# Attention kernel: four steps instead of three between scores and weighing, and projections cut into halves

**Profiler page.** The page is one execution under the profiler, slowest core; times in us unless marked ns, Lnnn a source line. Parts: engine busy times, 40 slices in busy tenths (PEclk is TensorE's granted clock), DMA queues, the critical chain, the costliest instruction groups (busy, mean ns, idle before and its releaser), DMA issues. The chain is left out here.

```text
span 3652.9 us, 49865 instructions
## 1 busy us (share of the span) xinstructions
PE 3375.3 (92%) x16274; PEld 2691.8 (74%) x16274; DVE 1941.1 (53%) x3088; ACT 1706.4 (47%) x2243; POOL 1939.7 (53%) x1158
## 2 busy tenths in 40 slices
PE   1799999999999999999999489999999999999997
PEld 0576776767767677677676278888888888888886
DVE  1367666675676666756667444433444334443443
ACT  1367565675675756756757433322333223332232
POOL 0377676685776767757868534343343433434331
PEclk9999999999999999999999789999999999999999
DMA  4454454452544544535434411111111111111110
GB/s 129 97 122 113 97 137 94 98 131 72 127 110 97 129 94 98 131 83 126 109 94 99 139 49 41 41 40 40 32 40 40 40 40 32 40 40 41 40 32 17
DMA packets 127098, 290.30 MB, mean 79 GB/s; under 512 B 33968, under 2 KB 58800, under 8 KB 125816
## 3 DMA queue, kind: packets, MB, share of 16 engines
q1 hardware_dynamic: 121140, 268.85, 30.2%
q10 hardware_dynamic: 5776, 19.17, 2.0%
HBM read 163.52 MB, written 35.96 MB: 55 GB/s over the span
## 5 line engine op out<-in xcount | busy, mean ns | idle before, releaser
L478 POOL TENSOR_TENSOR p_lo<-probs,p_hi 120x900 fp32r<-120x900 f32 (+1 forms) x512 | 1090.0, 2144 | 449.7 <-ACT p_hi L551 417.0
L634 DVE CUSTOM_DVE_ANT_0 st<-st,bias 120x900 f32<-120x900 f32 x512 | 561.7, 1105 | 258.7 <-PE st L740 255.0
L649 DVE TENSOR_TENSOR probs<-st,bias 120x900 f32<-120x900 f32 (+1 forms) x512 | 556.1, 1091 | 264.0 <-PE st L767 217.0
L1124 ACT ACTIVATE g<-h_ps,b_col 128x360 f32<-128x360 f32 x320 | 179.9, 562 | 1022.6 <-PE h_ps L1305 1022.6
L548 ACT ACTIVATE probs<-probs 120x900 f32<-120x900 f32 (+1 forms) x512 | 485.9, 949 | 232.1 <-DVE probs L649 227.0
L1202 DVE TENSOR_TENSOR h_lo<-g,h_hi 128x360 fp32r<-128x360 f32 x320 | 192.3, 601 | 746.9 <-ACT h_hi L1129 746.9
L551 ACT ACTIVATE p_hi<-probs 120x900 fp32r<-120x900 f32 (+1 forms) x512 | 490.5, 958 | 49.2 <-ACT probs L548 3.0
L1305 PE MATMUL h_ps<-parts_hi,w_hi 128*128 128x360 f32 x1280 | 418.2, 327 | 4.9 <-issue 4.9
L1305 PE MATMUL h_ps<-parts_hi,w_lo 128*128 128x360 f32 x1280 | 419.1, 327 | 0.0
L1305 PE MATMUL h_ps<-parts_lo,w_hi 128*128 128x360 f32 x1280 | 416.8, 326 | 0.0
L968 POOL TENSOR_TENSOR res<-res,g_row 120x512 f32<-120x512 f32 x117 | 159.6, 1392 | 463.1 <-PE z_ps L1294 445.3
(11 more groups left out here) (99 smaller groups left out, 5393.0 us busy)
## 6 DMA issues: line engine op xcount, KB each, us to landing
bias<-skew SPq DMA_DIRECT2D x256, 210.9 KB, 4.8
w_qk<-qk_weights SPq DMA_DIRECT2D x64, 512.0 KB, 5.9
q_hi<-q_hi SPq DMA_DIRECT2D x128, 225.0 KB, 3.9
x_lo<-x_t SPq DMA_DIRECT2D x32, 450.0 KB, 5.4
k_hilo<-k_padded SPq DMA_DIRECT2D x64, 225.0 KB, 2.8
k_hi<-k_padded SPq DMA_DIRECT2D x64, 225.0 KB, 4.5
k_hilo<-qk_lo SPq DMA_DIRECT2D x64, 225.0 KB, 4.1
q_lom<-qk_lo SPq DMA_DIRECT2D x64, 225.0 KB, 4.2
```

The costliest lines, as they stand in the source:

```text
L478: nc.gpsimd.tensor_tensor(p_lo[0:m, s % LO_RING], probs[0:m, s % FULL_RING], p_hi[0:m, s % HI_RING].bitcast(F32), ALU.subtract).then_inc(l ...
L634: nc.vector.tensor_tensor_reduce(a, a, window(h, TILE, top), 1.0, -3e38, ALU.add, ALU.max, maxima[:, t:t + 1]).then_inc(maxed, 1)
L649: nc.vector.tensor_tensor(halves(probs[0:m, s % FULL_RING, :]), ring[HELD["S", s]][0:m, :, 0:HALF], window(h, m, top), ALU.add).then_inc(b ...
```

**Starting point.**

- time, median of 3 runs: 3655.17 us (3652.27 to 3659.44)
- the profiled execution: time, span: 3654.7 us, 3652.9 us
- PE busy over the span: 3375.3 us (92%)
- POOL, DVE, ACT busy: 1939.7, 1941.1, 1706.4 us
- one `p_lo` subtraction on POOL (120x900): 2144 ns, x512
- one bias addition on DVE (120x900): 1091 ns, x512
- one row maximum on DVE (120x900): 1105 ns, x512
- one exponential, one `p_hi` copy on ACT (120x900): 949 ns, 958 ns, x512 each

**Computes.**

```python
q = heads(x_seq @ w_q + b_q)
k = heads(x_seq @ w_k + b_k)
v = heads(x_seq @ w_v + b_v)
bias = (dist_bias[dist_idx] + dir_bias[dir_idx]).transpose(2, 0, 1)
scores = jnp.einsum('bhid,bhjd->bhij', q, k) / jnp.sqrt(jnp.float32(DK))
attn = jax.nn.softmax(scores + bias[None], axis=-1)
ctx = jnp.einsum('bhij,bhjd->bhid', attn, v)
```

**Modification.**

`LAG` goes from 3 to 4 and the `p_hi` ring from 4 to 5 buffers; the `p_lo` and `probs` rings keep 3. The first projection of head 0, made whole in step 0, becomes two halves in steps 0 and 1, the second one's halves move to steps 2 and 3, and in step 0 the half goes between the two passes of the scores. Head 0's maxima scores go one to a step at first. Head 7's halves go from steps 2, 3, 5, 6 to steps 3, 4, 5, 6. Some PSUM buffers are named by hand (`HELD`). The last step's maxima scores are computed for 60 rows in place of 120, so `q_hi` needs no padding, and the bias window is 1740 columns long in place of 1800.

```diff
+WINDOW_READ = (GRID + ROWS * (TILES - 1)) * GRID
...
-        FULL_RING, HI_RING, LO_RING = 3, 4, 3
+        FULL_RING, HI_RING, LO_RING = 3, 5, 3
...
-        bias = sb("bias", [TILE, BIAS_RING, WINDOW])
+        bias = sb("bias", [TILE, BIAS_RING, WINDOW_READ])
...
-        LAG = 3
-        PROJECT = {(0, 0): (0, 1, (0, 1)), (0, 1): (1, 1, (0,)), (0, 2): (1, 1, (1,)),
+        LAG = 4
+        PROJECT = {(0, 0): (0, 1, (0,)), (0, 1): (0, 1, (1,)), (0, 2): (1, 1, (0,)), (0, 3): (1, 1, (1,)),
...
-                   (7, 2): (0, 4, (0,)), (7, 3): (0, 4, (1,)), (7, 5): (1, 4, (0,)), (7, 6): (1, 4, (1,))}
-        FILLING = [((), (0,)), ((), (1,)), ((2,), (3,)), ((4,), (5,)), ((), (6,)), ((), (7,)), ((), ()), ((), ())]
+                   (7, 3): (0, 4, (0,)), (7, 4): (0, 4, (1,)), (7, 5): (1, 4, (0,)), (7, 6): (1, 4, (1,))}
+        FILLING = [((), (0,)), ((), (1,)), ((), (2,)), ((), (3,)), ((4,), (5,)), ((), (6,)), ((), (7,)), ((), ())]
...
-        LATE_V = [1, 2, 0, 0, 0, 0, 0, 0]
+        LATE_V = [2, 2, 0, 0, 0, 0, 0, 0]
...
-        UPPER = {(0, 4): (1, K_EVEN), (0, 5): (1, Q_BOTH), (0, 6): (1, K_ODD),
+        UPPER = {(0, 4): (1, K_EVEN), (0, 6): (1, Q_BOTH), (0, 7): (1, K_ODD),
...
+        QK_IN_ROW = ((0, 1), (7, 4))
...
-        HELD, AFTER = {("J", PROJECTIONS): 1, ("J", PROJECTIONS + 1): 1}, {}
+        HELD, AFTER = {("J", PROJECTIONS): 1, ("J", PROJECTIONS + 1): 1,
+                       ("T", 0): 2, ("S", 0): 0, ("F", TILES): 2, ("J", 2): 1, ("T", NH - 1): 1}, {}
...
-                    for n in range(2):
-                        mm = nc.tensor.matmul(ring[HELD["F", TILES * h + t]][0:TILE, n, 0:HALF], q_hi[:, t * TILE:(t + 1) * TILE],
+                    m = tile_rows(t)
+                    for n in range(2):
+                        mm = nc.tensor.matmul(ring[HELD["F", TILES * h + t]][0:m, n, 0:HALF], q_hi[:, t * TILE:t * TILE + m],
...
-                            if t == 0 and h:
+                            if (h, t) == (0, 0):
+                                project_step(b, h, t, has_next)
+                                lower_scores(b, h, t)
+                                late.append((b, h, t))
+                                for j in before + after:
+                                    first_scores(b, h + 1, j)
+                                continue
+                            if t == 0:
```

More of the change, by code:

```diff
@@ L178, in _ @@
                     nc.gpsimd.memset(v_lo[:, t, :, DK:DK + 1].bitcast(F32), 0.0)
-                nc.gpsimd.memset(k_padded[0:DK, 1].bitcast(F32), 0.0)
-                nc.gpsimd.memset(q_hi[:, S:SPAD].bitcast(F32), 0.0).then_inc(constant_step, 1)
+                nc.gpsimd.memset(k_padded[0:DK, 1].bitcast(F32), 0.0).then_inc(constant_step, 1)
                 pool.wait_ge(constant_step, 6)
@@ L252, in attention @@
         first_seen = sem("first_seen")
+        maxima_set = sem("maxima_set")
         maxed = sem("maxed")
@@ L315, in image_order @@
                         yield "F", TILES * (h + 1) + i
[L316 to L319, removed]
+                    back = t - 1 if (h, t - 1) in QK_IN_ROW else t - 2
+                    if (h, back) in PROJECT and 1 in PROJECT[h, back][2] and (back == t - 1 or (h, back) not in QK_IN_ROW):
+                        yield "staged", 2 * PROJECT[h, back][1] + PROJECT[h, back][0]
                     if (h, t) in PROJECT and 0 in PROJECT[h, t][2]:
@@ L383, in load_bias @@
                         o = (ROWS - 1 - a) * GRID
-                        sp.dma_start(bias[a * GRID:(a + 1) * GRID, h % BIAS_RING, :], dram["skew"][h, :, o:o + WINDOW])\
+                        sp.dma_start(bias[a * GRID:(a + 1) * GRID, h % BIAS_RING, :], dram["skew"][h, :, o:o + WINDOW_READ])\
                           .then_inc(bias_landed[h % BIAS_RING], 16)
@@ L390, in pack_upper @@
                     sp.wait_ge(pair_hi, b * SPLITS + (3 * c + 2 + s))
-                    upper_k, upper_q = k_padded[r:r + DK, s], q_hi[r:r + DK, 0:S]
+                    upper_k, upper_q = k_padded[r:r + DK, s], q_hi[r:r + DK, :]
                     for to, what in ((k_hilo[0:DK, s], upper_k), (q_hi2[0:DK, s], upper_q),
@@ L461, in lower_pair @@
                     if part == Q_BOTH:
-                        nc.gpsimd.tensor_tensor(qk_lo[:, 0], qk_f[:, 0], q_hi[:, 0:S].bitcast(F32),
+                        nc.gpsimd.tensor_tensor(qk_lo[:, 0], qk_f[:, 0], q_hi[:, :].bitcast(F32),
                                                 ALU.subtract).then_inc(pair_lo, 1)
@@ L535, in upper_pair @@
                     if part == Q_BOTH:
-                        nc.scalar.activation(q_hi[:, 0:S], qk_f[:, 0], ACT.Copy).then_inc(pair_hi, 1)
+                        nc.scalar.activation(q_hi[:, :], qk_f[:, 0], ACT.Copy).then_inc(pair_hi, 1)
                     else:
@@ L630, in first_max @@
                     top = (SHIFTS - ROWS + 1 - ROWS * t) * GRID + GRID - 1
-                    a = ring[HELD["F", TILES * h + t]][0:TILE, :, 0:HALF]
+                    m = tile_rows(t)
+                    a = ring[HELD["F", TILES * h + t]][0:m, :, 0:HALF]
                     dve.wait_ge(first_ready, b * STEPS + (TILES * h + t + 1))
                     dve.sem_inc(first_seen, 1)
-                    nc.vector.tensor_tensor_reduce(a, a, window(h, TILE, top),
-                                                   1.0, -3e38, ALU.add, ALU.max, maxima[:, t:t + 1]).then_inc(maxed, 1)
+                    nc.vector.tensor_tensor_reduce(a, a, window(h, m, top),
+                                                   1.0, -3e38, ALU.add, ALU.max, maxima[0:m, t:t + 1]).then_inc(maxed, 1)
                 def spread_max(b, h):
@@ L663, in values @@
                             first_max(b, 0, i)
+                nc.vector.memset(maxima[:, :], 0.0).then_inc(maxima_set, 1)
+                dve.wait_ge(maxima_set, 1)
                 dve.wait_ge(small_landed, 48)
@@ L1361, in build @@
             "ctx_sb": sb("ctx_sb", [SPREAD_AT + TILES, SPAD]),
-            "q_hi": sb("q_hi", [P, SPAD], F32R),
+            "q_hi": sb("q_hi", [P, S], F32R),
             "k_padded": sb("k_padded", [P, 2, S], F32R),
```

**After the run.** Run time went up by 1.4%.

The changed kernel takes 3705.29 us (median of 4 runs, 3701.39 to 3710.52) against 3654.74 us before: a ratio of 1.0135, 95% interval 1.0119 to 1.0151. It is 50 us slower; 40 us faster had been forecast.

The account below looks back on a forecast made before the run. Attention was taken to be bound by PE. Terms of 22 + 8 + 9 + 5 + 4 = 48 us, some expected back at the next wait, gave 40 us less: 3615 us, range 3585 to 3652.

Parts of the forecast that it names:

- Only waits and slow-clock time can be given back, the latter 4 us: Attention: all matmuls stay, so only PE's waits (75.6 us) and lower-clock time can go; image starts give perhaps 4 us.
- The fourth step takes 22 of the 31 us of waiting for `p_lo`: Weighing in attention: a fourth step adds some 2.5 us to the deadline for `p_lo`, removing 22 of 31.0 us.
- In head 0, 8 of 11.6 us go: Step 0 of head 0: new buffers and the half projection remove about 8 of 7.6 + 4.0 us of waits.
- one maxima score per step frees their 6.8 us: Maxima scores: one per step should free 6.8 us, counted with the context copy's wait as 9 us together.
- In head 7 the half projection in step 4 covers the copy's 5.5 us: Head 7, step 4: the half projection covers the context copy's 5.5 us, 9 us together with the maxima scores.
- 5 us less of projections waiting for `probs`: Projections waiting for a buffer in attention: 5 of 20.7 us go.
- Some of the gain will turn up at the next wait: PE's waits: some of the 48 us sum turns up at the next wait, so 40 us less is forecast.
- The strongest way to a slower kernel: POOL starts tiles a step later; PE stalls about 0.4 us for each of 64 heads; 3680 us; 0.08 for slower.

**Why the prediction was wrong.**

The main cause of the 50 us is one chain in heads 1 and 3. Its links are POOL's subtraction for `p_lo`, POOL's split of the queries (the subtraction that gives their low part), ACT's staging (the copy of a finished projection out of PSUM) and ACT's context copy (of a finished head's result out of PSUM, before which PE cannot weigh the next head). The change asks for a tile's weighing four steps after its scores but keeps three `p_lo` buffers, so POOL's wait for PE rose from 28.2 to 374.1 us; the queries' split comes late behind it, ACT's staging waits for the split (79.0 us, 16 times, none before), and the context copy, which the longer lag moved from step 2 to step 3, stands behind the staging in ACT's program. PE's wait for the copy rose from 5.5 to 38.4 us, and behind half of these waits in heads 1 and 3 (8 of 16) PE ran at the half clock, 1.2 in place of 2.4 GHz, for 3 to 6 us. With the split put ahead of POOL's subtraction, and nothing else, the changed kernel took 3644.86 us in place of 3705.29, and the wait for the copy was 4.1 us. With a fourth `p_lo` buffer in place of the fifth `p_hi` buffer it took 3651.07 us.

The chain is not all that went wrong, for without it the kernel is 12 us faster than before (3644.86 against 3656.96 in the same series) and not 40. Of PE's waits before, 47.2 us are gone there (30.8 for `p_lo`, 6.8 of the maxima scores, 4.0 for the spread maxima, 4.2 for DVE's taking of the values, 1.4 for the copy), but 36.5 came back: 23.6 of score passes and 8.7 of projections waiting for `probs`, 4.2 of projections waiting for staging.

The Trainium skill's page "PSUM — Partial Sum Buffer", section "Engine vs sequencer instructions", says that the queues of ScalarE, VectorE and GpSimd are strictly first in, first out. The trace agrees for ACT: the copy's input was complete near 1192.2 us, and it began at 1194.78, right behind the staging that had waited 4.89 us.

Point by point:

- *Only waits and slow-clock time can be given back, the latter 4 us.* Half right. The number of matmuls is the same, but the slow-clock time rose: PE's busy time grew by 21.3 us. The forecast took a slow stretch at one image's start, about 1 us, for that of every image; it stood at one start of eight (granted clock 0.61, and 1.00 at the other seven). It did go, and longer ones came behind the new waits.
- *The fourth step takes 22 of the 31 us of waiting for `p_lo`.* Right, and under-sized: 30.8 us went.
- *In head 0, 8 of 11.6 us go, and one maxima score per step frees their 6.8 us.* Right for the first, 8.4 us. The second was no gain: that wait is gone, but in head 0 of every image the next scores now wait 0.86 us for `probs`, 6.8 us in all, and with the lag back at 3 they do so too.
- *In head 7 the half projection in step 4 covers the copy's 5.5 us.* This is the step that failed, in its reading and in its path. The wait stood in head 5 of seven images, 0.69 us each, and in head 7 only of the last image, which has no projection there; the half projection had nothing to cover. That the copy moves from step 2 to step 3, in heads 1 and 3 behind a staging that itself waits for POOL, was not followed. These two heads got waits of 2.10 to 2.29 us in every image, 34.3 us, and 4.1 us of the old wait stayed: 38.4 us in all, where the forecast had most of 5.5 us going.
- *5 us less of projections waiting for `probs`.* Wrong: 8.7 us more. In head 7 the first half projection now waits 3.37 us in place of 2.10; DVE's splits of the next image's input, 1.8 to 2.4 us each, stand between its bias additions there, before the change as well. With the lag back at 3 this total was still 26.9 us, so most of the rise came with the new places; that the move of head 7's first half projection from step 2 to step 3 makes it is argued, not shown.
- *Some of the gain will turn up at the next wait; 8 us were kept back for it.* The kind was right and the size was not. The score passes' wait for `probs` rose by 23.6 us. Of these 6.8 are the new wait in head 0; most of the rest is 2.29 us before step 6 of head 5. There POOL ran with hardly a break (0.2 us at most) on two splits and `p_lo` tiles, DVE waited 2.46 us for `p_lo` before it could add the bias, and PE waited for DVE. With the lag back at 3 the score passes waited 8.1 us and the weighing 29.0 us for `p_lo`; with lag 4 it was 24.9 and 0.2. So the fourth step took back at one buffer 16.8 of the 28.8 us that it gave at another; `probs` still has three buffers. A fourth `probs` buffer was not tried.
- *The strongest way to a slower kernel: three `p_lo` buffers let POOL start later; 3680 us.* Its beginning is what happened. Its path was not: it was put on `probs` and spread over all 64 heads, where the measured cost was mainly the copy in two heads an image. With two `p_lo` buffers in the kernel before, the late POOL alone cost 17 us; in the changed kernel with the split put ahead it cost nothing that shows, though POOL still waited 313.9 us for PE. A chance of 0.08 was too small for a mechanism that the diff shows: it lengthens the lag by one and one ring by one, and leaves the two other rings.

What stays open is why one pause of PE is followed by the half clock and another of the same length is not. The half-clock stretches were counted in PE's timelines: 8, together 28.9 us, before; 21, together 89.5 us, after; 12, together 41.0 us, with the split ahead. At 0.34 us lost of every 0.75 us this gives coarse estimates: 28 us where busy time grew by 21.3, and 22 us where it fell again by 23.0.

**What to carry to other kernels.**

When the distance between producer and consumer grows by a step, look at every ring that lives across it: a ring that stays behind holds back its producer (here POOL's wait for PE went from 28.2 to 374.1 us), and all that this engine does later in its program. Whether that costs time depends on what waits for those later operations. Follow each moved instruction in the queue of its own engine: what stands ahead of it now, and what does that wait for? A wait removed on the busiest engine is a gain only when the next ring on the way has room: here the longer lag took the wait for `p_lo` from 29.0 to 0.2 us and raised that of the score passes for `probs` from 8.1 to 24.9 us.

**What the runs showed of the hardware.**

In this kernel waits cost more than their length. When 34.3 us of waiting for the copy went, 23.0 us of busy time went with them, at the same number of matmuls. Behind PE pauses of 2.15, 2.29 and 3.37 us the granted clock was 0.50 to 0.55 in the stretches shown, the lower of the two levels, and a pair of matmuls started every 0.75 us in place of 0.41; behind a pause of 2.11 us it was 1.00. In the kernel before, seven images have a pause of 1.50 to 1.52 us in head 3; behind four of them the granted clock was 0.50 to 0.55, behind three it was 1.00. The same length of pause thus cost little or much.
